# A two-layer gated transformer block: new engine orders, 15 warm-up products, 23 filler products and two weight loads exchanged

## The edit

All four lists are replaced by others with the same work in another order and with other banks. There are 15 warm-up products in place of 8: twelve ahead of `x0` (the transposition of the first normalized input) and three behind it, in a bank chosen by the program. A word such as `pw2_2@4*4` now makes TensorE run four products of 128x128 on the identity matrix into the step's bank, once the bank is free and before the step waits for its data; the step then overwrites them. There are 23 such products at ten steps, all in the second block. The second sequence's input `y1` is issued third on its queue instead of fourth; the weight piece for head pairs 2 and 3 of four moves to ScalarE's queue, and that for the last pairs moves behind `w1`.

```diff
 TENSOR_ORDER = """
-warm0@ warm1@ ... warm7@ x0@0 qk0_1@1 qk0_0@2 v0_0@3 x1@4 v0_1@5 qk0_2@6 sc0_1@70
-sc0_0@31 f0_0@5 qk0_4@2 f0_1@4 qk0_7@6 sc0_2@05 pt0@3 pt1@4 pt3@1 ob0@7 pt2@3 pt4@4 pv0_0@1 r0_0@0 qk0_6@7 sc0_4@53
...
-ht2_0@6 gb0@3 ap0@1 sx2_0@4056 z2@3 ss2_3@1574 sh2_2@0 x3@2 pw2_0@6 sx2_1@3740 h3_0@6 k3_0@2 q3_0@5 sh2_3@0 k3_1@1
-q3_1@7 h3_1@4 pw2_1@2 w3@3 sx2_3@5670 ab2_0@4 ss3_0@2134 sx2_2@6547 pw2_3@3 sh3_0@0 ss3_1@1624 pw2_2@5 sx3_0@3072
-ht3_1@6 ab2_1@5 ht3_0@4 sh3_1@3 ss3_2@1267 at2@5 z3@4 ss3_3@3075 pw3_0@1 sh3_2@2 y2@6 sx3_1@4317 sx3_2@2610 sh3_3@7
-pw3_1@3 sx3_3@5427 ab3_0@0 pw3_2@1 pw3_3@3 ab3_1@6 at3@4 y3@2
+warm0@ warm1@ ... warm11@ x0@0 warm12@ warm13@ warm14@
+qk0_1@1 qk0_0@2 v0_0@3 qk0_2@4 qk0_3@5 sc0_0@67 sc0_1@01 v0_1@3 x1@2 ob0@4 qk0_4@6 qk0_5@1 sc0_2@30 pt1@5 r0_1@4 pt0@7
...
+sh2_0@3 r1_7@7 gb0@5 ss2_3@6014 ht2_1@7 o1_1@3 ss2_2@2517 o1_0@6 sx2_0@0431 z2@5 sx2_1@7260 sh2_2@3 sh2_3@4 ap0@1 w2@5
+x3@2*2 sx2_2@3640 pw2_0@5 h3_0@7 q3_0@1 k3_0@2 pw2_1@5 h3_1@0 q3_1@3 k3_1@6 sx2_3@1257 ab2_0@0 pw2_2@4*4 ss3_0@6102
+w3@7 pw2_3@4 ss3_1@3521 sh3_0@7*3 ht3_1@0 ht3_0@6 ab2_1@4 ss3_2@5103 z3@6 at2@2 sx3_0@4730 sh3_1@5 y2@2 sh3_2@6
+ss3_3@4135 sx3_1@2067*1 pw3_0@4*1 sx3_2@1605 sh3_3@2 pw3_1@3 sx3_3@7452 ab3_0@6*1 pw3_2@1 pw3_3@3*1 ab3_1@0*3 at3@7*4
+y3@4*3
 """.split()

 VECTOR_ORDER = """
-mask0 stat0 var0 wsl0 xn0 wsl1 stat1 xl0 var1 wvl0 wsl2 xn1 wll0 ql0_1 ql0_0 xl1 mx3 ql0_2 mx0 mx2 mx1 fc0_1 hb0 mean0
+mask0 stat0 var0 xn0 wsl1 wvl0 stat1 xl0 var1 wsl2 xn1 ql0_1 ql0_0 wsl3 ql0_2 mx0 mx3 mx2 mx1 hb0 vc0_1 ql0_3 obc0
...
@@ order tables
-    banks_of = {n: [int(b) for b in banks] for n, _, banks in (w.partition("@") for w in TENSOR_ORDER)}
+    banks_of = {n: [int(b) for b in banks.partition("*")[0]] for n, _, banks in (w.partition("@") for w in TENSOR_ORDER)}
+    fills_of = {w.partition("@")[0]: int(w.partition("*")[2]) for w in TENSOR_ORDER if "*" in w}
...
+    warm_names = [n for n in tensor_names if parts_of(n)[0] == "warm"]
+    until_warm = tensor_names[:tensor_names.index(warm_names[-1])]
+    WARM_BANK = max(b for b in range(8) if not any(b in banks_of[n] for n in until_warm))
@@ sync
             sp.dma_start(x_rows[:, 0:1], y[:, 0:1]).then_inc(loaded["y0"], 16)
             sp.dma_start(qk_rest_sb[:, 0], qk_rest[0]).then_inc(loaded["qkw1"], 16)
-            sp.dma_start(qk_rest_sb[:, 1], qk_rest[1]).then_inc(loaded["qkw2"], 16)
             sp.dma_start(x_rows[:, 1:SEQS], y[:, 1:SEQS]).then_inc(loaded["y1"], 16)
             sp.dma_start(w1_raw[:, :], w1).then_inc(loaded["w1"], 16)
+            sp.dma_start(qk_rest_sb[:, 2], qk_rest[2]).then_inc(loaded["qkw3"], 16)
             sp.dma_start(w2_sb[:, :, :], w2).then_inc(loaded["w2"], 16)
@@ tensor
             def warm_up(n):
                 pe.wait_ge(const_ready, 2)
-                return pe.matmul(psum[:, 7, 0:P], ident[:, :], ident[:, :], start=True, stop=True)
+                return pe.matmul(psum[:, WARM_BANK, 0:P], ident[:, :], ident[:, :], start=True, stop=True)
...
             for name in tensor_names:
                 kind, n = parts_of(name)
+                if name in fills_of:
+                    to = room(name)[0]
+                    for _ in range(fills_of[name]):
+                        pe.matmul(to[:, 0:P], ident[:, :], ident[:, :], start=True, stop=True)
                 if kind == "warm":
                     last = warm_up(*n)
@@ scalar
             act.dma_start(qk_first_sb[:, :], qk_first).then_inc(loaded["qkw0"], 16)
             act.dma_start(wv_raw[:, :], wv0).then_inc(loaded["wv"], 16)
-            act.dma_start(qk_rest_sb[:, 2], qk_rest[2]).then_inc(loaded["qkw3"], 16)
+            act.dma_start(qk_rest_sb[:, 1], qk_rest[1]).then_inc(loaded["qkw2"], 16)
```

More of the change, by code:

```diff
@@ L29 @@
 TENSOR_ORDER = """
-warm0@ warm1@ warm2@ warm3@ warm4@ warm5@ warm6@ warm7@ x0@0 qk0_1@1 qk0_0@2 v0_0@3 x1@4 v0_1@5 qk0_2@6 sc0_1@70
-sc0_0@31 f0_0@5 qk0_4@2 f0_1@4 qk0_7@6 sc0_2@05 pt0@3 pt1@4 pt3@1 ob0@7 pt2@3 pt4@4 pv0_0@1 r0_0@0 qk0_6@7 sc0_4@53
-pv0_1@4 r0_2@2 pt5@0 v0_3@1 pt8@5 qk0_3@6 pt9@0 r0_1@3 v0_2@2 r0_4@1 qk0_5@5 sc0_3@30 pv0_2@6 z0@2 sc0_7@45 sc0_5@63
-pt6@1 pt7@7 pv0_4@2 r0_3@0 qk1_1@1 pt10@7 pt11@6 pv0_3@2 sc0_6@03 pv0_5@7 r0_5@6 pt14@2 qk1_2@5 pt15@4 r0_7@6 pt12@0
-pt13@1 qk1_3@7 qk1_0@3 pv0_6@2 r0_6@4 sc1_1@60 sc1_0@15 pv0_7@3 v1_0@4 cut0@2 pt19@0 o0_1@3 o0_0@1 pt17@7 r1_1@0
@@ L40 @@
-q3_1@7 h3_1@4 pw2_1@2 w3@3 sx2_3@5670 ab2_0@4 ss3_0@2134 sx2_2@6547 pw2_3@3 sh3_0@0 ss3_1@1624 pw2_2@5 sx3_0@3072
-ht3_1@6 ab2_1@5 ht3_0@4 sh3_1@3 ss3_2@1267 at2@5 z3@4 ss3_3@3075 pw3_0@1 sh3_2@2 y2@6 sx3_1@4317 sx3_2@2610 sh3_3@7
-pw3_1@3 sx3_3@5427 ab3_0@0 pw3_2@1 pw3_3@3 ab3_1@6 at3@4 y3@2
+warm0@ warm1@ warm2@ warm3@ warm4@ warm5@ warm6@ warm7@ warm8@ warm9@ warm10@ warm11@ x0@0 warm12@ warm13@ warm14@
+qk0_1@1 qk0_0@2 v0_0@3 qk0_2@4 qk0_3@5 sc0_0@67 sc0_1@01 v0_1@3 x1@2 ob0@4 qk0_4@6 qk0_5@1 sc0_2@30 pt1@5 r0_1@4 pt0@7
@@ new lines @@
+pt2@6 v0_3@5 qk0_7@0 pt4@1 sc0_3@63 qk0_6@4 r0_0@5 pt5@2 pt3@7 pv0_0@1 pt6@6 r0_2@7 f0_1@5 pt7@2 sc0_4@36 sc0_5@15
+pv0_3@4 pv0_2@7 pt9@2 f0_0@6 pt10@0 pt8@1 pv0_1@3 sc0_7@27 sc0_6@61 r0_3@5 pt11@3 z0@0 pt14@7 r0_5@2 pt12@5 qk1_0@3
+pt13@6 r0_4@4 pt15@7 r0_6@1 v0_2@2 qk1_3@5 sc1_0@04 pv0_5@6 pv0_4@7 pv0_7@3 pv0_6@2 r0_7@6 qk1_2@4 qk1_1@5 o0_1@7
+o0_0@0 sc1_2@12 sc1_1@63 qk1_4@4 qk1_5@5 pt20@7 pt16@0 f1_1@1 v1_0@3 r1_0@4 cut0@6 x2@3 qk1_6@2 qk1_7@5 sc1_3@07
+pt21@1 pt19@4 pt18@6 v1_1@3 k2_0@1 q2_0@4 pt17@2 f1_0@6 k2_1@3 sc1_4@12 sc1_5@47 pv1_0@6 pv1_1@0 r1_1@3 q2_1@1 v1_3@6
@@ new lines @@
+pt24@4 sc1_7@52 sc1_6@36 r1_2@1 pt23@0 v1_2@4 pt25@7 pt30@5 r1_4@0 h2_1@1 pt22@7 h2_0@6 z1@4 pt29@7 pv1_2@1 pv1_3@6
+pt28@4 pt26@3 r1_3@7 pv1_4@1 ss2_1@2504 pt31@7 r1_6@3 pv1_6@6 pt27@1 ss2_0@5743 pv1_7@2 pv1_5@0 r1_5@6 ht2_0@1 sh2_1@4
+sh2_0@3 r1_7@7 gb0@5 ss2_3@6014 ht2_1@7 o1_1@3 ss2_2@2517 o1_0@6 sx2_0@0431 z2@5 sx2_1@7260 sh2_2@3 sh2_3@4 ap0@1 w2@5
+x3@2*2 sx2_2@3640 pw2_0@5 h3_0@7 q3_0@1 k3_0@2 pw2_1@5 h3_1@0 q3_1@3 k3_1@6 sx2_3@1257 ab2_0@0 pw2_2@4*4 ss3_0@6102
+w3@7 pw2_3@4 ss3_1@3521 sh3_0@7*3 ht3_1@0 ht3_0@6 ab2_1@4 ss3_2@5103 z3@6 at2@2 sx3_0@4730 sh3_1@5 y2@2 sh3_2@6
@@ L43 @@
+ss3_3@4135 sx3_1@2067*1 pw3_0@4*1 sx3_2@1605 sh3_3@2 pw3_1@3 sx3_3@7452 ab3_0@6*1 pw3_2@1 pw3_3@3*1 ab3_1@0*3 at3@7*4
+y3@4*3
 """.split()
 SCALAR_ORDER = """
-wsh0 wsh1 wvh1 xh0 wvh0 wsh2 wsh3 wlh0 qh0_1 qh0_0 vc0_0 xh1 vc0_1 qh0_2 sg0 sg1 ex3 fc0_0 ex0 ex1 ex2 pc0 pc1 pc3 ex4
-ex5 qh0_4 sum1 sum0 absp0 sg3 sg2 qh0_7 ex8 ex9 rc0_2 pc8 qh0_3 rc0_1 vc0_2 qh0_5 qh0_6 ex6 rc0_4 ex7 th0 pc6 ex10
-ex11 pc10 pc11 ex15 ex14 qh1_1 ex12 ex13 pc15 qh1_2 pc13 qh1_0 rc0_6 qh1_3 ex19 ex16 ex18 ex17 pc17 rc1_1 pc18 pc16
@@ L49 @@
[L49 to L52, removed]
+wsh0 wsh1 wvh0 wvh1 xh0 wsh2 wlh0 qh0_1 qh0_0 vc0_0 wsh3 qh0_2 qh0_3 ex0 ex3 ex2 ex1 qh0_4 xh1 sg1 qh0_5 pc1 ex5 ex4
@@ new lines @@
+rc0_1 pc0 sum0 pc4 sg0 sg3 sum1 ex6 qh0_6 ex7 sg2 absp0 fc0_1 rc0_2 qh0_7 ex9 ex10 ex8 fc0_0 ex11 pc10 ex15 ex14 ex12
+ex13 pc12 qh1_0 rc0_4 th0 pc15 vc0_2 qh1_3 ex17 ex16 rc0_6 rc0_7 qh1_2 qh1_1 ex20 qh1_4 ex19 ex18 qh1_5 ex21 pc16 pc20
+rc1_0 xh2 qh1_6 pc21 pc19 pc18 vc1_1 rw2_1 pc17 ex23 ex22 qh1_7 ex24 ex26 ex25 rc1_1 vc1_3 pc24 ex27 ex30 pc23 ex29
+vc1_2 ge2_1 ge2_0 ex28 th1 ex31 rc1_4 pc28 pc26 hn2 pc31 rc1_6 pc27 rc1_5 hc2_0 hc2_1 es32 es34 es33 es35 es37 es38
+es39 th2 es36 xh3 es43 es40 es41 ge3_0 ge3_1 es42 es44 es45 es47 bc2_2 es46 wc3 hn3 bc2_3 hc3_1 hc3_0 tc2 es48 es50
@@ L53 @@
+es51 es49 th3 es54 es53 es52 es55 es59 es57 es56 es58 es60 es61 es62 es63 bc3_3 tc3
 """.split()
 VECTOR_ORDER = """
-mask0 stat0 var0 wsl0 xn0 wsl1 stat1 xl0 var1 wvl0 wsl2 xn1 wll0 ql0_1 ql0_0 xl1 mx3 ql0_2 mx0 mx2 mx1 fc0_1 hb0 mean0
-mx4 mx5 iv0_1 iv0_0 scale0 obc0 pc2 pc4 ql0_4 rc0_0 iv0_2 ac0_0 mx8 mx9 ql0_7 pc5 vc0_3 iv0_4 pc9 ql0_3 ac0_1 mx6
-ql0_5 ac0_2 ql0_6 mx7 zr0 iv0_3 mx10 mx11 pc7 gt0 ac0_4 rc0_3 mx14 mx15 iv0_5 ac0_3 mx12 mx13 iv0_7 rc0_5 ql1_1 ac0_5
-pc14 rc0_7 pc12 iv0_6 ql1_2 ql1_0 ac0_6 mx19 mx18 mx16 mx17 ac0_7 ql1_3 pc19 cutc0 iv1_1 vc1_0 under0 u0_1 under1
@@ L60 @@
[L60 to L64, removed]
@@ L65 @@
-hm3 ms48 bc2_3 sa3_0 ms54 ms53 ms55 ms52 hc3_1 nm2_1 sa3_1 ms59 ms56 ms57 ms58 zr3 ms60 ms62 gt3 sa3_2 us2 ms61 upd2
-ms63 sa3_3 bc3_1 nm3_0 bc3_2 nm3_1 us3 upd3
+mask0 stat0 var0 xn0 wsl1 wvl0 stat1 xl0 var1 wsl2 xn1 ql0_1 ql0_0 wsl3 ql0_2 mx0 mx3 mx2 mx1 hb0 vc0_1 ql0_3 obc0
+iv0_1 iv0_0 ql0_4 mx5 mx4 ql0_5 pc2 vc0_3 xl1 iv0_2 mean0 mx6 mx7 scale0 pc3 rc0_0 pc5 pc6 ac0_0 ql0_6 pc7 mx9 mx10
+ql0_7 mx8 mx11 pc9 iv0_3 iv0_4 ac0_2 pc8 ac0_1 iv0_5 mx15 mx14 mx13 mx12 rc0_3 pc11 ac0_3 iv0_7 pc14 rc0_5 iv0_6 zr0
@@ new lines @@
+pc13 ql1_0 gt0 mx17 mx16 ac0_5 ql1_3 ac0_4 iv1_0 ac0_6 ac0_7 ql1_2 ql1_1 u0_1 u0_0 upd0 mx20 stat2 mx19 var2 mx18
+ql1_4 mx21 xn2 vc1_0 ql1_5 iv1_1 fc1_1 iv1_2 cutc0 under0 under1 xl2 mx22 mx23 ql1_6 tern1 tern0 rw2_0 fc1_0 rw2_3
+mx24 mx26 mx25 ac1_0 ql1_7 mx27 iv1_3 rw2_2 ac1_1 iv1_4 tp2_2 mx30 mx31 iv1_5 mx29 rc1_2 pc25 mx28 projw0 pc22 hs2_1
```

(10 more changed lines are left out.)

## The computation

```python
xn = layernorm(x)
s = attention0(xn)              # 16 heads of 64 channels, exact fp32 weights, softmax
g = silu(relu(xn @ w1 + b1) @ w2 + b2)
x = x + s * g
xn = layernorm(x)
s = attention1(xn)              # 16 heads of 8 channels, weights alpha * sign(W)
h = layernorm(gelu(xn @ ternary(W_fc).T)) * ln_w + ln_b
g = silu(h @ ternary(W_proj).T)
x = x + s * g
```

## Where the time went without the edit

| what | before |
|---|---|
| median of 3 runs | 160.12 us (159.57 to 160.58) |
| profiled execution, its own time | 160.46 us |
| its span on the slowest core (core 3) | 158.9 us |
| spans of the 8 cores | 153.6 to 158.9 us |
| mean granted TensorE clock, core 3; all cores | 0.915; 0.915 to 0.971 |
| busy on core 3: TensorE, VectorE, ScalarE, GpSimd | 134.2, 119.7, 105.3, 40.4 us |
| chain that ended last, by engine | PE 77%, DMA 7%, issue 6%, DVE 5% |

### One profiled run, no edit

How to read it: one execution, slowest core, us unless ns; L and a number is a source line. 1 busy time by engine, 2 the same in 40 slices (tenths; PEclk the granted TensorE clock), 3 DMA queues, 4 the chain that set the end, 5 groups by cost and what they waited for, 6 DMA issues and landing times.

```text
span 158.9 us, 4535 instructions; the slowest of 8 cores (153.6 to 158.9 us)
## 1 busy us (share of the span) xinstructions
PE 134.2 (84%) x1170; PEld 104.6 (66%) x1170; DVE 119.7 (75%) x288; ACT 105.3 (66%) x282; POOL 40.4 (25%) x55
## 2 busy tenths in 40 slices
PE   4414999999999998999999998989888489976831
PEld 4404899779877976998766786878665336853411
DVE  1337859986776969878979999997899876994212
ACT  3155589978688939278979896342979883547520
POOL 7244100211014110310203048461118930030000
PEclk9965599999999999999999999999999755998795
DMA  5899820000000000000000000000000000000000
GB/s 75 183 262 357 248 103 6 0 0 4 0 6 2 0 0 4 0 6 4 0 0 4 0 6 2 0 4 0 0 6 0 0 0 4 2 6 33 0 0 33
DMA packets 2903, 5.41 MB, mean 34 GB/s; under 512 B 320, under 2 KB 1344, under 8 KB 2880
## 3 DMA queue, kind: packets, MB, share of 16 engines
q1 hardware_dynamic: 2448, 4.06, 9.0%
q10 hardware_dynamic: 432, 1.07, 2.6%
HBM read 4.87 MB, written 0.26 MB: 32 GB/s over the span
## 4 chain that ended last, share of the span: by engine, by line
PE 77%; DMA 7%; issue 6%; DVE 5%; ACT 2%; SPq 1%; DVEq 0%; ACTq 0%
PE psum L472 10%; PE psum L453 9%; PE psum L442 8%; PE psum L602 7%; DMA x_rows<-y 7%; PE psum L408 5%; PE psum L518 5%; PE psum L409 5%; PE psum L410 4%; PE psum L508 4%; PE psum L460 3%; PE psum L589 2%; PE psum L569 2%; PE psum L613 2%; PE psum L579 2%
## 5 line engine op out<-in xcount | busy, mean ns | idle before, releaser
L769 ACT ACTIVATE probs<-psum,neg_max 128x256 f32<-128x256 f32 x64 | 29.7, 492 | 1.9 <-DVE neg_max L996 1.4
L996 DVE TENSOR_REDUCE neg_max<-psum 128x2 f32<-128x512 f32 x32 | 20.7, 684 | 5.8 <-PE psum L442 5.5
L361 POOL TENSOR_TENSOR inv_wide<-row_inv,ones 128x256 f32<-128x256 f32 x16 | 9.8, 612 | 59.6 <-DVE row_inv L1015 47.8
L1008 DVE TENSOR_REDUCE max_wide<-psum 128x2 f32<-128x512 f32 x32 | 20.7, 684 | 1.1 <-PE psum L569 0.9
L775 ACT ACTIVATE probs_t<-psum 128x512 f32<-128x512 f32 x32 | 16.5, 607 | 3.7 <-PE psum L589 3.6
L453 PE MATMUL psum<-ident,probs 128*128 128x128 f32 x128 | 18.2, 275 | 0.0
L472 PE MATMUL psum<-probs_t,v_rows 128*64 128x256 f32 x128 | 17.3, 391 | 0.3 <-issue 0.3
L453 PEld LDWEIGHTS psum<-ident,probs 128*128 128x128 f32 x128 | 14.4, 141 | 2.2 <-issue 1.3
L769 ACT ACTIVATION_READ_ACCUMULATOR probs<-psum,neg_max 128x1 f32 x64 | 14.3, 224 | 0.0
L408 PE MATMUL psum<-xt_high,qk_high_w 128*128 128x256 f32 x32 | 10.3, 323 | 3.8 <-DVE xt_low L979 3.8
L866 DVE COPY probs_t<-psum 128x512 f32<-128x512 f32 x19 | 12.5, 680 | 1.2 <-PE psum L453 0.9
(11 more groups left out here) (193 smaller groups left out, 333.3 us busy)
## 6 DMA issues: line engine op xcount, KB each, us to landing
qk_rest_sb<-qk_rest SPq DMA_DIRECT2D x2, 256.0 KB, 9.0
wv_raw<-wv ACTq DMA_DIRECT2D x1, 512.0 KB, 8.3
wo_t<-wo SPq DMA_DIRECT2D x1, 512.0 KB, 11.4
wqk_xt<-wqk_t SPq DMA_DIRECT2D x1, 512.0 KB, 13.6
wqk_x<-wqk_rows SPq DMA_DIRECT2D x1, 512.0 KB, 13.6
qk_first_sb<-qk_first ACTq DMA_DIRECT2D x1, 274.5 KB, 5.5
x_rows<-y SPq DMA_DIRECT2D x2, 128.0 KB, 7.8
qk_rest_sb<-qk_rest ACTq DMA_DIRECT2D x1, 256.0 KB, 10.6
```

What stands on the lines that cost most here:

```text
L769: last = act.activation(probs[:, h % RP, t, :], src[:, t * TOKENS:(t + 1) * TOKENS], ACT.Exp, bias=neg_max[:, h % RM, t:t + 1], accum_out= ...
L996: dve.tensor_reduce(neg_max[:, h % RM, :], src.rearrange("p (t k) -> p t k", t=TILES), AX.X, ALU.max, negate=True).then_inc(own, 1)
L1008: dve.tensor_reduce(max_wide[:, unit1(i, u) % 2, :, at], src.rearrange("p (t k) -> p t k", t=TILES), AX.X, ALU.max, negate=True).then_inc( ...
```

## Timing with the edit

Change in run time: -3.2%.

| what | before | after |
|---|---|---|
| median | 159.94 us (159.57 to 160.58, 4 runs) | 154.68 us (154.52 to 155.65, 4 runs) |
| ratio | | 0.9675, 95% interval 0.9613 to 0.9737 |
| profiled execution, its own time; span of its slowest core | 160.46; 158.9 us | 155.65; 154.1 us (core 7) |
| spans of the 8 cores | 153.6 to 158.9 us | 150.4 to 154.1 us |
| granted clock of the 8 cores | 0.915 to 0.971 | 0.962 to 0.989 |

The kernel became 3.3% faster. In some executions, whatever the kernel, the cores of one die show a lower clock than the others and the time is longer; ratios and intervals leave those out, and so does the time in the last row of the table of experiments (two of its four executions).

What follows compares the result with a forecast made beforehand. TensorE was taken to bound the kernel, with gains left only at both ends. The terms 0.9 + 1.2 + 2.8 + 1.0 - 1.3 = 4.6 us gave 155.5 us, range 151.5 to 159.5 us.

Steps and rivals of the forecast that it cites:

- its five terms: Earlier y1 0.9, warm-ups 1.2, clock held by fillers 2.8, array modes 1.0, given back 1.3 us.
- The fillers can hold the clock up: Second block, 125 to 135 and 145 to 150 us: fillers run where TensorE would wait; half counted, 2.8 us.
- Fillers that are still running when the data comes: Late fillers, together with waits the new order makes for itself, give about 1.3 us back.
- 15 warm-ups: Start, 10 to 20 us: twelve before x0 and three behind narrow the idle stretch without closing it; 1.2 us.
- y1 one load earlier: Start: the chain hangs on y1's load; issued one 256 KB load earlier, it comes 0.9 us sooner.
- Steps of one array mode together: Chain of the second block: issue gaps are 7.7 us; grouping steps by array mode takes 1 us off.
- The rival: Fixed lists meet unplanned landings: 2 us new waits, 1 us exposed fillers, 162 us; chance 0.12 for slower by over 1%.

Runs made afterwards that it cites:

- the last row of the table of experiments: The change without fillers, with the scores step ss3_1 moved ahead of w3 and pw2_3: 154.87 us, 0.9702 of the kernel before.

## Review

### Why the time came out as forecast, and most of the terms did not

The main cause: the new orders place work between TensorE's waits in the second block, so that its idle time is no longer crowded, and the clock stays at its upper level. With the new orders and the exchanged loads alone, 8 warm-ups and no filler, the kernel took 153.57 us against 159.75 us. The last stretch, from the transposition that opens the last item to the last product, fell from 40.25 to 35.36 us on the median core: TensorE's busy time from 31.19 to 26.66 us, its idle time only from 9.52 to 8.65 us. About 0.7 us of the busy time is two steps that now run ahead of the stretch (an estimate: their products took 0.51 and 0.39 us on the slowest core before, and overlap their neighbours'); the other 3.8 us or so is the same work at 2.4 in place of 1.2 GHz. Of the median core's busy time in the stretch, 11.1 us fell into time at 1.2 GHz before and 1.2 us with the orders and loads alone. That the place of the idle time decides is shown by one move: with one scores step put ahead of two ready steps, in the change without fillers, the idle time stayed the same (8.66 against 8.63 us), the clock fell 11 to 13 us into the stretch on 8 of 8 cores instead of none that early, and the kernel went from 152.7 to 154.87 us. The new order is not proof against the fall everywhere: without fillers it still came on 1 of 16 cores 14 us into the stretch, and on 9 of 16 in its last 2 us.

Point by point:

- **Forecast 155.5 us, measured 154.68 us; a gain of 4.6 us forecast, 5.3 us measured.** The sum held, in part by luck; of its five terms the one that carried it was put down to the wrong part of the change, and that the clock was worth more than counted was made up by a smaller gain at the start and by dearer fillers.
- **"The fillers can hold the clock up", 2.8 us.** This step failed. The clock does stay up, and that was worth about 3.8 us. But the new orders do it; the fillers only take away the last fall, in the last 2 us, which cost 0.5 to 0.7 us on 3 of 8 cores and next to nothing on a fourth. Without them the kernel is at 152.7 us, 2 us faster than with them: they add 6.0 us of busy time to the last stretch and only 4.1 us of it lies in waits. Put into the old order at the change's steps they cost 1.2% (161.63 us), and the clock fell all the same.
- **"Fillers that are still running when the data comes", part of 1.3 us given back.** The mechanism was right and the term too small: the fillers by themselves took 1.9 us of the stretch (1.3 us in the kernels with 8 warm-ups).
- **15 warm-ups, 1.2 us by a faster start.** Right in kind, not resolved in the time. With the new orders and 15 warm-ups the full pace (256-column products 0.12 us apart, not 0.21) began 3.7 us behind the first product on the median of 32 cores, and within 0.2 us on 8 of them; with the new orders and 8 it began 4.7 us behind on the median of 16, and never sooner than 3.5 us. At half pace that 1 us is some 0.5 us of work, an estimate, less than half of the forecast. On the slowest core before and after it did not come (a clock of 0.54 before and 0.53 after from 10 to 20 us; full pace 5.5 and 5.9 us behind the first product). Going back to 8 warm-ups gave -0.6 us with fillers and +0.9 us without.
- **The second sequence's input y1 one load earlier, 0.9 us.** The landing was right: a median of 10.38 us, against 11.32 us with the old loads in the changed kernel. What it was to bring was mis-sized. The first product starts at a median of 12.06 us, against 12.38 us before and 12.48 us with the old loads in the changed kernel, 0.3 to 0.4 us; on core 0 of the changed kernel y1 had landed 0.9 us before VectorE, busy with a weight, took it up. The same start varies as much between executions (11.36 us without fillers), and a gain in the time isn't resolved.
- **Steps of one array mode together, 1 us.** Not tested alone. The changes of mode in TensorE's list went from 54 to 44 ahead of x3 (the transposition that opens the last item) and stayed at 26 behind it, fillers not counted; from the first product to x3 the median core took 0.9 us less with the orders and loads alone, and the slowest core's "issue" gaps in the chain behind 98 us went from 7.7 to 6.3 us. The Trainium skill, TensorEngine Tiling (Array Packing), Key Properties, says that a change of tiling mode drains TensorE; the trace agrees as far as it goes, since a 256-column product at the upper clock moves the chain on by 0.31 us behind a change of mode and by 0.12 us otherwise.
- **The rival, lists laid out beforehand that meet other landings, 162 us.** It did not come. In the profiled execution the changed kernel's last stretch took 36.6 to 36.7 us on all 8 cores, whatever their start; before it took 38.3 to 41.6 us. (Its price does not add up as written: 2 and 1 us on top of 160.1 us make 163.1 us.)

Open: which swap in the lists gives the spread, why the clock fell on one core and stayed up on others with the same busy time in each slice, and how the loads, the modes and the order ahead of x3 share the remaining 1 to 2 us.

On the clock, the Trainium skill, TensorE: Matmul & The Clock Gate, "A second HAM failure mode: psum-queue depth-cycling", describes a kernel whose TensorE idles for very short times between groups of products while it cycles through PSUM banks, often enough that the clock swings between its two levels. The trace before agrees: on its slowest core no wait behind 98 us is longer than 1.2 us, and the clock falls twice ahead of the last product.

### What to carry to other kernels

Where TensorE waits for another engine again and again, look at its busy time in short slices (2 us here) beside the granted clock: if the clock falls behind the sparse ones, move real, ready work between the waits before adding products that nobody reads. Here that was worth about 4 us of busy time with nearly the same idle time, while the 23 unread products cost 1.3 to 1.9 us. When a change has several parts that aim at one effect, time it without each; here the best kernel of all was the change without one of its parts, 152.7 us.

### What the runs showed of the hardware

- A filler placed in a wait shields that place only: with both sparse slices of the kernel before filled, the fall of the clock moved from 10 to 12.5 us behind the start of the last item (x3) to 16 to 17 us on 7 of 8 cores, to the next slice with 0.65 us of work in 2 us.
- The same busy time does not always bring the same clock. With the new orders, 8 warm-ups and no filler, six cores had the same slices of 2 us up to 14 us behind x3 within 0.02 us, the last three with 1.18, 1.60 and 0.90 us of work; on one of them the clock fell there, on the other five it did not.
- The granted clock in the rows does not always tell the pace at the start. On core 5 before, the rows from 4 us on say 1.00, and yet 256-column products start 0.21 us apart, the pace of 1.2 GHz, until 17.62 us, where they pass to 0.12 us. Three of its rows (start us, us, then the instruction):

```profile
12.57 0.41 PE L410 MATMUL psum<-xt_low,qk_high_w 128*128 128x256 f32 x1
12.78 0.41 PE L408 MATMUL psum<-xt_high,qk_high_w 128*128 128x256 f32 x1
...
17.74 0.28 PE L409 MATMUL psum<-xt_high,qk_low_w 128*128 128x256 f32 x1
```

The Trainium skill, TensorE: Matmul & The Clock Gate, "Seeing it yourself", warns that the clock's trace events have been observed to be unreliable on trn2; the start of this core looks like such a case. Behind x3 the rows and the durations go together.
- In the same kernel and execution (the change without fillers) the first 256-column products ran at the upper pace from 11.0 to 11.6 us on in four cores (1, 2, 5 and 6) and at the lower until 15.8 us or later in the other four: the start differs from core to core by more than the warm-ups changed it.
